# A constant of ScalarE's score square: from a column of SBUF to a number in the instruction

## What was changed

The square of the scores takes the constant 1/√2 that it adds as a number. The column of SBUF that held it, the VectorE memset that filled the column, and ScalarE's wait for that memset go away. All else, the order of the work included, stays.

```diff
-    c_rs = consts[:, 0:1]
     c_eps = consts[:, 1:2]
...
             dst = ub[g % NU][:, :].rearrange("p (a w) -> p a w", a=2)[:, :, 0:cols]
-            lane.wait_ge(s_const, 1)
             lane.wait_ge(s_scores, g + 1)
             if g >= NU:
                 lane.wait_ge(s_outputs, g - NU + 1)
-            scalar.activation(dst, src, AF.Square, bias=c_rs, scale=RSQRT2).then_inc(s_square, 1)
+            scalar.activation(dst, src, AF.Square, bias=RSQRT2, scale=RSQRT2).then_inc(s_square, 1)
...
-        vector.memset(consts[:, 0:1], RSQRT2)
         vector.memset(consts[:, 1:2], EPS_LN)
```

## What the kernel has to compute

```python
# attention: 16 heads of 64, causal, with 1 + s + s*s/2 in place of exp(s)
s = jnp.einsum('bhqd,bhkd->bhqk', q * d ** (-0.5), k)
attn = jnp.where(causal, 1.0 + s + 0.5 * s * s, 0.0)
o = jnp.einsum('bhqk,bhkd->bhqd', attn, v) / (jnp.sum(attn, axis=-1, keepdims=True) + 1e-6)
x = layernorm(x + o_by_rows @ Wo.T)
# product on rows quantized to int8
x_scale = jnp.maximum(jnp.max(jnp.abs(x), axis=-1, keepdims=True), 1e-6) / 127.0
x_q = jnp.clip(jnp.round(x / x_scale), -128, 127)
x = layernorm(x + (x_q @ weight_q.T) * x_scale * weight_scale + bias)
```

## Baseline

| what | value |
|---|---|
| time, median of 3 runs | 691.82 us (687.77 to 698.49) |
| time of the profiled execution | 690.04 us |
| its span on the slowest core | 688.5 us |
| spans of the 8 cores | 678.7 to 688.5 us |
| TensorE matmul busy | 575.2 us (84%) |
| ScalarE busy | 368.1 us (53%) |
| VectorE busy | 339.4 us (49%) |
| GpSimd busy | 76.0 us (11%) |

### Profiler output for the unedited kernel

How to read it: one execution, slowest core, us unless ns; L and a number is a source line. 1 busy time by engine, 2 the same in 40 slices (tenths; PEclk the granted TensorE clock), 3 DMA queues, 4 the chain that set the end, 5 groups by cost and what they waited for, 6 DMA issues and landing times.

```text
span 688.5 us, 9679 instructions; the slowest of 8 cores (678.7 to 688.5 us)
## 1 busy us (share of the span) xinstructions
PE 575.2 (84%) x2809; PEld 213.5 (31%) x2809; DVE 339.4 (49%) x755; ACT 368.1 (53%) x417; POOL 76.0 (11%) x124
## 2 busy tenths in 40 slices
PE   1988998962998997989999989899888998975573
PEld 0333443420333332323333333333222232232231
DVE  0234456621587665424766544432453254375865
ACT  0000443330555664446777767679888898932221
POOL 9000012232122111122000000010000000000000
PEclk9999999995899999999999999999998999998777
DMA  8996356656328223565312020241000000016003
GB/s 147 168 151 103 46 88 116 100 133 137 61 73 167 54 87 99 86 163 121 60 27 47 24 85 25 85 155 31 15 18 17 24 23 25 24 69 199 1 0 123
DMA packets 31075, 54.69 MB, mean 79 GB/s; under 512 B 9136, under 2 KB 9136, under 8 KB 31024
## 3 DMA queue, kind: packets, MB, share of 16 engines
q0 software_dynamic: 14976, 31.46, 25.5%
q1 hardware_dynamic: 16048, 22.61, 11.1%
HBM read 61.13 MB, written 8.52 MB: 101 GB/s over the span
## 4 chain that ended last, share of the span: by engine, by line
PE 55%; DMA 17%; DVE 8%; issue 8%; ACT 6%; SPq 2%; POOL 2%; DVEq 0%; ACTq 0%; POOLq 0%
PE oab L810 16%; PE ps L784 10%; PE fb L695 10%; PE fb L743 6%; PE fb L767 6%; DMA wv_sb<-wv 5%; DMA zscr<-rz 5%; PE fb L707 4%; ACT u L848 4%; DMA rzb<-zscr 3%; DMA zg<-osb 2%; DMA zg<-x 2%; PE oab L804 2%; ACT osb L854 1%; DVE fb L1045 1%
## 5 line engine op out<-in xcount | busy, mean ns | idle before, releaser
L848 ACT ACTIVATE u<-ps,consts 128x1024 f16<-128x1024 f32 (+1 forms) x288 | 301.6, 1066 | 170.7 <-PE ps L784 166.8
L810 PE MATMUL oab<-u,vx 128*128 128x512 f16 (+3 forms) x640 | 170.6, 357 | 2.1 <-DVE u L952 2.0
L784 PE MATMUL ps<-qT,kT 64*128 64x512 f16 (+3 forms) x640 | 110.7, 359 | 3.9 <-ACT u L848 3.9
L743 PE MATMUL fb<-wo_sb,slot 128*128 128x512 f16 x256 | 72.3, 402 | 27.4 <-POOL slot L651 11.9
L952 DVE SCALAR_TENSOR_TENSOR u<-u,cst_sb 128x256 f16<-128x256 f16 (+1 forms) x96 | 50.3, 527 | 85.1 <-ACT u L848 84.5
L767 PE MATMUL fb<-wf_sb,xqT 128*128 128x512 f16 x256 | 69.5, 402 | 8.1 <-DMA wf_sb<-wf 2.3
L695 PE MATMUL fb<-slot,wr 128*128 128x512 f16 x256 | 70.5, 392 | 5.0 <-DVE bs L944 2.5
L707 PE MATMUL fb<-wv_sb,slot 128*128 128x512 f16 x256 | 64.2, 383 | 6.1 <-DMA wv_sb<-wv 3.3
L784 PEld LDWEIGHTS ps<-qT,kT 64*128 64x128 f16 x640 | 28.5, 93 | 125.8 <-issue 125.2
L810 PEld LDWEIGHTS oab<-u,vx 128*128 128x128 f16 x640 | 40.0, 98 | 63.6 <-issue 52.1
L860 ACT ACTIVATE junk<-x 128x1024 int8<-128x1024 f32 x32 | 33.7, 1055 | 34.4 <-DVE x L983 18.9
(11 more groups left out here) (70 smaller groups left out, 455.4 us busy)
## 6 DMA issues: line engine op xcount, KB each, us to landing
rzb<-zscr SPq DMA_DIRECT2D x64, 128.0 KB, 3.0
x<-x_tok POOLq DMA_DIRECT2D x16, 512.0 KB, 5.7
out<-x SPq DMA_DIRECT2D x16, 512.0 KB, 3.2
slot<-xT POOLq DMA_DIRECT2D x16, 256.0 KB, 9.9
wr<-wk POOLq DMA_DIRECT2D x16, 256.0 KB, 5.4
wr<-wq POOLq DMA_DIRECT2D x16, 256.0 KB, 4.2
osb<-osb SPq DMA_DIRECT2D x28, 128.0 KB, 2.3
wk_sb<-wk POOLq DMA_DIRECT2D x8, 256.0 KB, 18.4
```

What stands on the lines that cost most here:

```text
L743: m = tensor.matmul(bk[:, :], slot[O_SLOT[c]][:, p * 512 + tt * 128: p * 512 + (tt + 1) * 128], wo[:, (half * NCH + p) * 512:(half * NCH + ...
L784: m = tensor.matmul(pt[:, ab * 512 + col: ab * 512 + col + w], kT[r:r + 64, p * T + kt * 128: p * T + (kt + 1) * 128], qT[r:r + 64, at + q ...
L810: m = tensor.matmul(oab[:, ab * 512 + qo: ab * 512 + qo + w], vx[:, base: base + 128], u[:, ab * 512 + col: ab * 512 + col + w], start=Fal ...
L848: scalar.activation(dst, src, AF.Square, bias=c_rs, scale=RSQRT2).then_inc(s_square, 1)
```

## Forecast, written ahead of the run

TensorE sets the pace to 445 us; from 445 to 590 us TensorE and ScalarE are both close to full. Gains of 3 us there and 1 us for spills gave 691.8 - 4 = 688 us, 8 times in 10 between 681 and 693.

## On the chip

Run time went down by 0.74%.

Timed side by side, 20 runs each, the kernel before took 693.79 us (median, 687.77 to 751.93) and the changed one 687.67 us (682.27 to 693.86). The ratio is 0.9926 with a 95% interval from 0.9904 to 0.9948: 0.0074 x 693.8 = 5.1 us faster, between 3.6 and 6.7 us. Runs in which one die was granted a lower clock than the other are left out of the ratio.

A forecast was written before the change was run, and what follows sets the result against it.

The forecast's parts named there:

- The price of one square: Each of the 288 squares of the scores on ScalarE takes about 95 ns less, 27 us of ScalarE in all.
- Steps with fill give nothing: From 445 to 590 us, steps with fill run at 1.29 us, above the square's 1.11, so shorter squares gain nothing.
- The last stage gives 3 us: From 445 to 590 us, about 104 shorter squares free 9.9 us of ScalarE, of which 3 us become gain.
- 1 us for spills that start earlier elsewhere: TensorE waits 9.0 us for the spill on ScalarE; spills that start earlier gain 1 us.
- The sum: Whole kernel: 3 us from 445 to 590 us plus 1 us for spills, 691.8 - 4 = 688 us.
- The strongest other side, a lower clock for a TensorE packed more densely: From 445 to 590 us, a clock of 0.94 instead of 0.98 costs 6 us and gives 694 us.
- The chain behind the last square stays: The chain after the last square, about 85 us, keeps its length.

## Afterwards

### Why the prediction was right

**Main cause.** The square of the scores is 89 ns shorter when the constant is a number (1113 to 1024 ns, the narrow form 686 to 597), and a part of that comes through to the end where TensorE stands waiting for ScalarE. With the number in place but the memset and the wait left in, the kernel took 0.993 of the time before (0.9885 to 0.9975), as the full change did (0.9926). With both constants of the square in a column, another 90 ns on each, it took 1.0071 (1.0027 to 1.0115).

**The price of one square, right.** It was forecast at 95 ns less, from the copy out of PSUM (105 ns under a square of its width) and the conversion with a number as its bias (94 ns under); 89 ns was measured. The estimate of 27 us of ScalarE freed compares with 25.6.

**Steps with fill give nothing, right.** Fill is the work of the projections and of the last product that TensorE gets between the steps of the attention; in such a step TensorE sets the pace, and ScalarE's idle time of 0.18 us became 0.27 us. Of 25.6 us freed in all, 5.1 us of time came out.

**The last stage gives 3 us, right in size, and made of two parts.** The last block of queries took 150.1 us instead of 153.2. One part is the shorter waits. On core 1, the seven waits of TensorE over 0.25 us in the first 79 us of the block were 0.61, 0.66, 0.87, 0.95, 0.77, 1.03 and 1.97 us before, and 0.47, 0.51, 0.69, 0.77, 0.59, 0.94 and 1.65 us with the change. The first six end with ScalarE and are shorter by 0.09 to 0.18 us each, one or two squares' worth. The seventh ends with a mask on VectorE, behind two reductions; with the number but the memset and the wait left in it was 1.92 us, so most of its 0.32 us doesn't come from the squares, and why it shrank is open.

The other part was not foreseen. Before, TensorE's clock fell to half for 3.4 or 6.8 us, 79 us into the block, on all 8 cores; with the change it did on 2. A fall of 3.4 us costs 0.7 us of time. Without one the block would have taken about 151.9 us before (51.5 + (51.9 - 0.7) + 49.2, the three parts of 40 squares on a core with the short fall), and it took 149.7 us with the change on the cores that had none. A core with the number in only seven squares whose clock didn't fall bears this out: it took 152.4 us, with one additional wait of 0.65 us. So about 2.2 us are shorter waits, an estimate, of which about 0.3 us is the wait for the mask, and about 1.1 us the clock (1.3 us lost to it before, 0.2 us with the change); an additional wait on three cores took 0.2 us back. That the sum came to the 3 us forecast is therefore partly luck.

**1 us for spills that start earlier elsewhere, right as far as it can be seen.** A spill is the copy of a pair of heads' results out of PSUM, and the next pair's first product waits for it. In the second and third blocks of queries TensorE waited 3.2 us for ScalarE's spills before and 1.95 us with the change, 1.2 us less, and nearly the same on each of the 8 cores. The two blocks together took 314.1 us before and 311.8 with the change; over the three kernels that had the number in them the mean is 312.2 us, over the five that had the column 314.4. That is about 2 us, but each figure is good to about 1 us only, and the kernel with both constants in the column took 314.4 us though its spills were waited for 1.0 us longer. So 1.2 us is shown as waits, and the other 0.8 us isn't shown to be an effect of the change.

**The sum.** The gain was forecast at 4 us and measured at 5.1, between 3.6 and 6.7, so the runs don't tell the two apart. The predicted 688 us lay beside the 687.67 us measured partly by luck, as it was taken from a before time of 691.8 us, which over 20 runs came out at 693.8.

**The strongest other side, a lower clock for a TensorE packed more densely, was the wrong way round.** In the stretch from 445 to 590 us the granted clock rose from 0.98 to 1.00.

**The chain behind the last square stays, right.** It took 84.0 us before and 83.7 us with the change.

**Two theories from after the prediction.** That the clock's fall was tied to the squares just ahead of it, or to the long wait, is refuted: with the number in only seven squares just ahead it still fell on 7 of 8 cores, and with the number in all but those seven, with a wait of 1.97 us, on 2 of 8. Nor is it the sum of idle time: with both constants in a column TensorE idled more than in any other kernel (14.7 us in the block) and the clock fell on none of 8 cores. What sets it off is open. That the cost of a longer square grows as the slack shrinks holds only weakly: where the clock plays no part, the step of 90 ns the other way cost 0.65 us in the last 40 squares of the last block, and the change gained 0.53 us there, and over the whole kernel the two steps (ratios 1.0071 and 0.9926) can't be told apart in size.

### What to carry to other kernels

A constant that is the same in every partition belongs into ScalarE's instruction; here a column cost about 90 ns for each of the square's two constants and each instruction, at 512 and at 1024 columns alike. What such a cut brings is not its sum (25.6 us here), but what arrives at the waits of the engine that sets the pace: count the places where that engine stands for this one, and how many shortened instructions lie in a row ahead of each. Where a few microseconds decide, look at the granted clock of each core at the same place of the work, since a fall that one version has and another hasn't (0.7 to 2.5 us here) can move a stage as much as the edit itself (2.2 us in the last block).

### What was not expected of the hardware

- Small shifts of the work went with a different granted clock of TensorE. At one place of the last block it was granted at half on 8 of 8 cores before, 2 of 8 with the number everywhere, 4 of 8 with the number in the last block or in its first 55 squares only, and 0 of 8 with both constants in the column, in one execution of each kernel. 3.4 us at half cost 0.7 us, 6.8 us cost 2.2 to 2.5 us. In the five kernels with the number in at least the first 55 squares of the block, 10 of 40 cores had one more wait of TensorE for a mask, of 0.25 to 1.35 us, some 58 us ahead of that place; the clock fell on all 10 of them, and on 4 of the other 30. That is a coincidence seen, not a cause shown: with the number in seven squares only, one of the two cores with such a wait kept its clock and the six without it lost theirs.
- Squares that follow one another overlap. Two of them took 2.12 us before, with 1.11 us for one, and 1.94 us with the change, with 1.02 us for one: 0.10 us less than their sum. So ScalarE's pace in a row of squares was 1.01 us for a square before and 0.92 us after. The first row is of the timeline before, the second of the changed kernel's:

```profile
489.60 2.12 ACT L848 ACTIVATE u<-ps,consts 128x1024 f16<-128x1024 f32 x2 [0.18 <-PE ps L784]
481.25 1.94 ACT L846 ACTIVATE u<-ps 128x1024 f16<-128x1024 f32 x2 [0.27 <-PE ps L783]
```

The Trainium skill, page "ScalarE: Activation LUTs", section "What ACT_TABLE_LOAD costs", states that ACTIVATEs back to back overlap by about 93 ns; the trace agrees, with about 100 ns.
